# The clip of the expert chunks on Pool, and three PSUM banks for the down products

### What is the reference?

```python
gu = jnp.einsum('th,ehn->ten', flat, gate_up_proj) + gate_up_bias
gate = jnp.minimum(gu[..., :I], LIMIT)             # I = 256, LIMIT = 7
up = jnp.clip(gu[..., I:], -LIMIT, LIMIT)
glu = gate * jax.nn.sigmoid(gate * ALPHA)
act = (up + 1.0) * glu
down = jnp.einsum('tei,eih->teh', act, down_proj) + down_bias
gathered = jnp.take_along_axis(down, topk_idx[:, :, None], axis=1)
out = (gathered * topk_w[:, :, None]).sum(axis=1)
```

### Which lines change?

Pool does the clip of a chunk right ahead of its product, instead of VectorE; ScalarE's wait on `u3_ready` (line 481) and Pool's own then refer to Pool's clip. Down product m goes to bank 4 + m % 3 instead of 4 + m % 2, and waits for the combine of m - 3 instead of m - 2. Bank 6 was that of the cross-attention outputs, so down product 2 waits until these are copied out.

```diff
+        down_bank = lambda m: 4 + m % 3
 ...
         def gate_times_up(pool, n):
+            pool.wait_ge(u1_ready, n + 1)
+            if n >= 2:
+                pool.wait_ge(gu3_ready, n - 1)
+            nc.gpsimd.tensor_scalar(u3[:, n % 2, :], u1[:, n % 2, :], -6.0, 8.0, ALU.max, ALU.min).then_inc(u3_ready, 1)
             pool.wait_ge(g1_ready, n + 1)
             pool.wait_ge(u3_ready, n + 1)
 ...
-                dve.wait_ge(u1_ready, n + 1)
-
-                nc.vector.tensor_scalar(u3[:, n % 2, :], u1[:, n % 2, :], -6.0, 8.0, ALU.max, ALU.min).then_inc(u3_ready, 1)
 ...
-                    nc.vector.scalar_tensor_tensor(acc[:, t, :], ps[:, 4 + m % 2, (t % 2) * D:(t % 2 + 1) * D], cwh[:, t, e:e + 1], acc[:, t, :],
+                    nc.vector.scalar_tensor_tensor(acc[:, t, :], ps[:, down_bank(m), (t % 2) * D:(t % 2 + 1) * D], cwh[:, t, e:e + 1], acc[:, t, :],
 ...
-                if m >= 2:
-
-                    if (m - 2) % NE == NE - 1:
-                        pe.wait_ge(acc_ready, 2 * ((m - 2) // NE + 1))
+                if m == 2:
+                    pe.wait_ge(oq_ready, UNITS)
+                if m >= 3:
+
+                    if (m - 3) % NE == NE - 1:
+                        pe.wait_ge(acc_ready, 2 * ((m - 3) // NE + 1))
                     else:
-                        pe.wait_ge(dn_used, 2 * (m - 1 - (m - 2) // NE))
+                        pe.wait_ge(dn_used, 2 * (m - 2 - (m - 3) // NE))
 ...
-                        last = mm(ps[:, 4 + m % 2, j * D:(j + 1) * D], act_sb[:, m % AHEAD, c, j * P:(j + 1) * P], dn_sb[:, e, c, :],
+                        last = mm(ps[:, down_bank(m), j * D:(j + 1) * D], act_sb[:, m % AHEAD, c, j * P:(j + 1) * P], dn_sb[:, e, c, :],
```

### What did one profiled run look like?

One profiled execution on the slowest core, in us unless ns is written; L12 is line 12 of the kernel. 1 busy time (PEld: TensorE's weight loads), 2 busy tenths in 40 slices (PEclk: granted clock), 3 DMA queues, 4 the chain that ended last, 5 costly groups with the idle time before them and its releaser, 6 DMA issues.

```text
span 147.8 us, 3221 instructions
## 1 busy us (share of the span) xinstructions
PE 128.5 (87%) x1140; PEld 77.2 (52%) x1141; DVE 119.2 (81%) x303; ACT 80.1 (54%) x176; POOL 44.1 (30%) x85
## 2 busy tenths in 40 slices
PE   5999887559649899999989989999999995999962
PEld 1356774333312344344343543555786994887961
DVE  6458797777978989999998496664889999999973
ACT  3036615910133988898878758784544751655610
POOL 8260001037202102102203023432445641654520
PEclk9999999999995999999999999999999999999999
DMA  4999418553606540000000000000000000010001
GB/s 117 375 327 350 122 22 151 118 99 58 132 0 123 100 75 4 7 4 4 4 0 11 0 4 0 4 0 0 4 4 0 0 0 0 0 36 2 4 0 36
DMA packets 8255, 8.49 MB, mean 57 GB/s; under 512 B 808, under 2 KB 6320, under 8 KB 8240
## 3 DMA queue, kind: packets, MB, share of 16 engines
q1 hardware_dynamic: 7952, 7.47, 21.0%
q10 hardware_dynamic: 288, 0.82, 1.8%
HBM read 4.75 MB, written 0.26 MB: 34 GB/s over the span
## 4 chain that ended last, share of the span: by engine, by line
PE 42%; DVE 34%; issue 6%; ACT 4%; POOL 4%; SPq 4%; DMA 4%; DVEq 0%; POOLq 0%; ACTq 0%
PE ps L1026 9%; DVE m L748 5%; PE ps L1041 5%; PE ps L999 5%; PE ps L983 5%; PE ps L1060 4%; PE ps L1044 4%; DVE big L729 4%; DVE big L710 4%; DVE xbo L740 3%; DMA xs<-x 3%; DVE xn L533 2%; PE ps L867 2%; SPq L255 2%; SPq L264 2%
## 5 line engine op out<-in xcount | busy, mean ns | idle before, releaser
L748 DVE TENSOR_REDUCE m<-ps 128x2 f32<-128x1024 f32 x32 | 38.0, 1222 | 3.3 <-PE ps L983 2.9
L457 ACT ACTIVATE pT<-ps 128x512 f32<-128x512 f32 x64 | 34.7, 596 | 7.8 <-PE ps L999 7.6
L313 POOL TENSOR_TENSOR big<-big 128x256 f32<-128x256 f32 x32 | 25.0, 783 | 33.3 <-DVE big L713 33.3
L1041 PE MATMUL ps<-xnT,wexp 128*128 128x256 f32 x64 | 20.3, 398 | 1.7 <-DVE big L710 1.7
L999 PE MATMUL ps<-qst,kst 64*128 64x256 bf16 x128 | 20.3, 278 | 0.9 <-ACT pT L457 0.8
L983 PE MATMUL ps<-kst,qst 64*128 64x512 bf16 x64 | 18.7, 396 | 2.7 <-DVE m L748 1.1
L482 ACT ACTIVATE big<-ps,bup 128x256 f32<-128x256 f32 x32 | 15.0, 469 | 10.6 <-PE ps L1044 10.3
L1026 PE MATMUL ps<-pT,vaug 128*32 128x256 f32 x256 | 20.4, 391 | 0.0
L486 ACT ACTIVATE big<-big 128x256 f32<-128x256 f32 x32 | 13.2, 414 | 11.7 <-DVE big L710 11.0
L1044 PE MATMUL ps<-xnT,wexp 128*128 128x256 f32 x64 | 19.0, 379 | 0.0
L1060 PE MATMUL ps<-wexp,big 128*128 128x128 f32 x128 | 17.2, 279 | 1.3 <-DVE xbo L740 1.3
(11 more groups left out here) (130 smaller groups left out, 150.0 us busy)
## 6 DMA issues: line engine op xcount, KB each, us to landing
wexp<-gu SPq DMA_DIRECT2D x1, 2048.0 KB, 11.4
kst<-kparts SPq DMA_DIRECT2D x16, 128.0 KB, 3.2
qst<-qparts SPq DMA_DIRECT2D x16, 64.0 KB, 2.5
ctx_sb<-ctxT ACTq DMA_DIRECT2D x1, 512.0 KB, 5.0
w<-pack SPq DMA_DIRECT2D x1, 412.0 KB, 5.4
w<-pack ACTq DMA_DIRECT2D x1, 290.0 KB, 3.7
xs<-x SPq DMA_DIRECT2D x2, 128.0 KB, 4.5
out<-xbo SPq DMA_DIRECT2D x2, 128.0 KB, 1.8
```

Source lines behind the costliest of these rows:

```text
L313: nc.gpsimd.tensor_tensor(gu3[:, n % 2, :], g1[:, n % 2, :], u3[:, n % 2, :], ALU.mult).then_inc(gu3_ready, 1)
L457: nc.scalar.activation(pT2[:, g % RING, 1 - k:4:2, :], psb(4 + k).rearrange("p (j q) -> p j q", j=2), ACT.Exp, scale=float(HD2) ** -0.5).t ...
L748: nc.vector.tensor_reduce(m2[:, qt, 2 * pair:2 * pair + 2], ps[:, s2_bank(g):s2_bank(g) + 2, :], AX.X, ALU.max, negate=True).then_inc(m2_r ...
L1041: mm(ps[:, n % 2, 0:S], gu_sb[:, e, c * P:(c + 1) * P], xnT[:, 2, b * S:(b + 1) * S], start=True, stop=True).then_inc(g_ps, 1)
```

### How long did it take before?

| | before |
|---|---|
| time, median of 3 runs (lowest to highest) | 150.91 us (150.72 to 151.16) |
| the profiled execution: its own time / its span | 149.65 us / 147.8 us |
| mean granted clock of TensorE | 0.988 |
| busy of the span: TensorE matmul / VectorE / ScalarE / Pool | 128.5 / 119.2 / 80.1 / 44.1 us |
| from 105 to 140 us: TensorE / VectorE / Pool busy | 33.02 / 33.11 / 17.29 us |
| from 140 to 148 us: TensorE / VectorE / Pool busy | 3.56 / 4.40 / 1.41 us |
| clip on VectorE, line 713 (32 times) | 303 ns each, 9.7 us |
| gate on VectorE, line 710; activation, line 729 | 475 ns; 433 ns each |

### What did the forecast say?

VectorE and TensorE together were taken to bound the last twelve chunks, then a tail; with Pool limiting, product 31 ends 0.6 us later, the third bank repays it: about -1.1 us, less 0.2, giving 150.0 us (148.9 to 152.2, 8 of 10).

### Faster or slower?

The kernel now needs 10.8% more time.

| | before | after |
|---|---|---|
| time, median (lowest to highest) | 151.03 us (150.72 to 151.21, 4 runs) | 166.58 us (165.97 to 167.52, 4 runs) |
| ratio after / before, 95% interval | | 1.108 (1.102 to 1.114) |
| profiled execution: its own time / span | 149.65 / 147.8 us | 167.52 / 165.7 us |
| busy: TensorE / VectorE / ScalarE / Pool | 128.5 / 119.2 / 80.1 / 44.1 us | 135.7 / 112.9 / 80.3 / 82.2 us |

The kernel became 10.8% slower, some 15.6 us; 150.0 us had been forecast. Pool's busy time grew by 38.1 us, VectorE's shrank by only 6.3 us.

A forecast was written before the change was run, and what follows sets the result against it.

The forecast's parts named there:

- Pool becomes the limit, at 1.43 us a chunk: Last chunks after the second routing: product 0.78, clip 0.55 and gap 0.1 us on Pool, just over the old 1.38 us.
- The prediction's way to a slower kernel: Clip on Pool costs 0.78 us like the product, a chunk 1.66 us, kernel 152.3 us; slower by over 0.3%: chance 0.26.
- The gap of 0.1 us: Time between dependent Pool instructions, added once to each chunk's clip and product on Pool.
- the sum: Timing estimate from chunk 20's product to the last combine: about -1.1 us, less 0.2 us for activations.
- 0.2 us for activations beside Pool's work: Taken off the gain of about 1.1 us, for activations VectorE must do while Pool is at work.
- The lag only builds up after chunk 20: Pool starts at 125.78 as before; eleven chunks of 1.43 us later product 31 ends at 142.3, 0.6 us later.
- The third bank gives 1.7 us in the tail: After activation 31 only down 15 (1.02 us) and its combine (0.6) follow, ending at 144.4 against 145.5.
- Freeing VectorE alone buys little, because TensorE is almost always busy: In the twelve last chunks, paced by VectorE and TensorE together, taking the clip off VectorE alone gains little; no size given.

### Why was the prediction wrong?

The main cause of the loss is the length of the clip on Pool. A chunk, one of the 32 steps of the expert stage, needs one clip, one product of gate and up half, and one activation on VectorE that joins the two. One clip of 256 columns takes 1.06 us by itself and 1.29 us beside a VectorE activation, where the same clip took 0.30 us on VectorE. With its product (0.73 us) and two gaps (0.22 us) a chunk occupies Pool for 2.24 us. In the kernel before, the chunks came every 1.70 us from chunk 4 on. After, from chunk 4 on, they come every 2.29 us: (159.11 - 97.40) / 27 against (140.91 - 95.06) / 27, from the starts of the products. That is 0.59 us x 27 = 15.9 us, and the measured loss is 15.6. The runs bear it out from both sides: with the clip on Pool and the old two banks the kernel took 167.48 us, with the clip left out altogether 144.61 us.

- **Pool becomes the limit, at 1.43 us a chunk.** That Pool becomes the limit was right, the size was not, and this is the step that failed: a chunk took 2.24 us. The clip was put at 0.55 us, between a 32-column instruction of one input (0.30 us) and the product of two tensors (0.78 us). That upper bound was not one: an instruction with one input and two arithmetic steps took longer than one with two inputs. With one of the two steps left out the clip still took 0.84 us, above the bound as well. So the second step accounts for 0.22 us of the miss. Of the 0.81 us between 1.43 and 2.24, the clip by itself makes 0.51, an activation beside it 0.23, the gaps 0.12, and the product was 0.05 shorter than assumed. The prediction's way to a slower kernel, with the clip as dear as the product, fell short for the same reason: it gave 152.3 us. The Trainium skill ("GPSIMD Engine Reference", section "Engine selection") calls one-input work on this engine roughly line-rate; the clip's 1.06 us for 256 columns against 0.30 on VectorE differs from that, and the measurement decides.
- **The gap of 0.1 us.** There are two gaps a chunk, 0.14 and 0.08 us; the sum counted one. This is 0.12 us a chunk.
- **0.2 us for activations beside Pool's work.** This was too small, since it was taken once and not per chunk. In the changed kernel 25 of the 32 clips took 1.29 us or more instead of 1.06. With the activation held back until the next chunk's clip was over, no clip took more than 1.12 us, but 17 of the 32 products took 1.00 us or more instead of 0.73. So an activation that started with a Pool instruction, or 0.05 us ahead of it, cost Pool 0.23 to 0.29 us each time. The Trainium skill ("SBUF — State Buffer", section "Who interferes with whom") says that a VectorE instruction with two inputs in this memory contends with a Pool instruction that reads it; the activation is of that kind, and the two runs agree. Holding it back made the kernel slower still, 172.52 us, as VectorE then waited in order for the clip.
- **The lag only builds up after chunk 20.** The sum let Pool start even at chunk 20. In the trace no clip waited for its input after chunk 4; Pool paused only 0.16 us at the normalisation and 0.77 us for the gate behind the second routing. From product 0 to product 20 the kernel already lost 5.75 us, and from there to product 31 another 9.65 (24.78 us instead of 15.13, where the sum had 15.7). Before, chunks 4 to 10 came every 2.03 us and chunks 11 to 19 every 1.64 us; both are quicker than 2.24, so Pool fell behind in both.
- **The third bank gives 1.7 us in the tail.** The direction was right: with three banks alone and the clip on VectorE the kernel took 148.80 us against 149.86, about 1.1 us less. The tail itself, from the last activation to the end of the last combine, shrank from 3.76 to 3.08 us. The sum left one down product and one combine behind the last activation. With three banks two down products were left, and the sum left out that the four last combines, in which VectorE adds the down products to the sum, stand behind the last activation in VectorE's program, and that these alone take 2.74 us. In the changed kernel the tail was 3.59 us, against 4.98 with the clip on Pool and two banks. It was that long because the last down product took 1.84 us instead of 1.02, at a mean granted clock of 0.78 in the last 6 us, after TensorE had been busy for 1.65 us of the 5 before. That TensorE's waits on Pool brought the clock down was not tried by itself.
- **Freeing VectorE alone buys little, because TensorE is almost always busy.** In the stretch that the sum looked at, this held: with the clip gone from both engines it took 21.01 us from chunk 20's gate (VectorE's first instruction of the chunk) to the end of the span, against 21.83 with the clip on VectorE and the same three banks. But the whole kernel took 144.61 us, about 4 us less, as chunk 20's gate started at 121.89 us instead of 124.97. The sum looked at no chunk before the 20th, and there TensorE had gaps: from product 0 to 2, where it had been busy for 4.05 of 5 us, the time fell from 5.43 to 4.29 us, and from product 11 to 20 from 17.10 to 15.59. Where TensorE was busy for all of 90 to 105 us in both kernels, nothing was won: from product 2 to 8 it took 13.50 and 13.47 us. Leaving the clip out also takes a step out of the chain of each chunk, so the run doesn't tell how much of the 4 us is VectorE's freed time.

### What carries over to other kernels?

Before work goes to another engine, take its price from a row with the same operation, size and number of arithmetic steps; a shorter instruction and one of another kind gave no bound here. Then compare the receiving engine's whole occupancy for a unit of work, gaps and the delay by its neighbour included, with the present pace of the unit: here 2.24 us against 1.70, and 0.5 us over the pace, 27 times, is nearly all of the loss. A buffer more takes away a wait only down to the next engine in the row, so add up the tail on each engine separately.

### What was unexpected of the hardware?

A Pool instruction with one float32 input of 128x256 took 0.84 us with one arithmetic step and 1.06 us with two, while Pool's product of two such tensors took 0.73 us by itself. What an activation and a Pool instruction cost each other depended on which started first. Two products with the activation held back until the clip was over:

```profile
142.15 1.01 POOL L318 TENSOR_TENSOR big<-big 128x256 f32<-128x256 f32 x1
142.15 0.42 DVE L733 SCALAR_TENSOR_TENSOR big<-big 128x256 f32<-128x256 f32 x1 [0.15 <-POOL big L313]
...
144.44 0.73 POOL L318 TENSOR_TENSOR big<-big 128x256 f32<-128x256 f32 x1
...
144.51 0.94 DVE L733 SCALAR_TENSOR_TENSOR big<-big 128x256 f32<-128x256 f32 x1 [1.22 <-POOL big L313]
```

An activation that started together with a product, or 0.05 us ahead of a clip, kept its 0.42 us, and the Pool instruction took 0.23 to 0.29 us longer. One that started 0.07 us after the product took 0.94 us itself, and the product kept its 0.73. The trace of the kernel before had such a meeting already, beside many milder ones, where the activation started 0.21 us ahead of the product and the product took 0.79 us:

```profile
134.14 0.73 POOL L313 TENSOR_TENSOR big<-big 128x256 f32<-128x256 f32 x1 [0.97 <-DVE big L713]
134.15 1.00 DVE L729 SCALAR_TENSOR_TENSOR big<-big 128x256 f32<-128x256 f32 x1
```
